# Low halves of the MLP weights on VectorE, two edge batches and 36 scatter columns in the first layer

**Trace summary.** How to read it: one execution, slowest core, us unless ns; L and a number is a source line. 1 busy time by engine, 2 the same in 40 slices (tenths; PEclk the granted TensorE clock), 3 DMA queues, 4 the chain that set the end, 5 groups by cost and what they waited for, 6 DMA issues and landing times.

```text
span 1778.7 us, 20156 instructions
## 1 busy us (share of the span) xinstructions
PE 1650.4 (93%) x7927; PEld 1310.2 (74%) x7927; DVE 1067.0 (60%) x1657; ACT 726.2 (41%) x966; POOL 978.6 (55%) x528
## 2 busy tenths in 40 slices
PE   7999998999899998999987999999999589999987
PEld 6777677888776667888866787877877478887863
DVE  7789877899767888343275434233342566432385
ACT  4636554333454654332313655565555221211112
POOL 3448422467778877677604866676666542424212
PEclk9999999999999999999998999999999799999998
DMA  8952121455422222433506877767775502122001
GB/s 285 242 157 25 1 74 31 124 120 105 96 42 25 1 1 48 95 48 48 180 28 251 287 258 247 270 243 267 257 247 184 164 5 72 48 71 71 1 0 48
DMA packets 147661, 212.06 MB, mean 119 GB/s; under 512 B 43724, under 2 KB 60336, under 8 KB 147472
## 3 DMA queue, kind: packets, MB, share of 16 engines
q1 hardware_dynamic: 98464, 176.96, 30.5%
q0 software_dynamic: 43984, 18.84, 9.1%
q10 hardware_dynamic: 5120, 14.99, 2.7%
HBM read 186.69 MB, written 30.08 MB: 122 GB/s over the span
## 4 chain that ended last, share of the span: by engine, by line
PE 67%; DVE 17%; DMA 5%; ACT 4%; POOL 3%; issue 3%; SPq 0%; DVEq 0%; POOLq 0%
PE PS L674 19%; PE PS L676 18%; PE PS L675 18%; PE PS L870 3%; DVE rden L1892 3%; DMA table_w<-edge_add,edge_ix 3%; PE PS L879 2%; PE PS L831 1%; PE PS L892 1%; PE PS L717 1%; POOL slots_x L2516 1%; DMA w_row<-in_edge_weight_dram 1%; DVE h_op L2118 1%; ACT W L1504 1%; DMA table_c<-edge_add,edge_ix 1%
## 5 line engine op out<-in xcount | busy, mean ns | idle before, releaser
L2396 POOL TENSOR_TENSOR W<-raw,W 128x2048 fp32r<-128x2048 f32 x34 | 162.9, 4794 | 262.2 <-ACT W L1250 262.2
L2478 POOL DMA_INDIRECT table_w<-edge_add,edge_ix x128 | 211.2, 1650 | 109.5 <-DMA table_w<-edge_add,edge_ix 69.2
L2478 POOL DMA_INDIRECT table_c<-edge_add,edge_ix x128 | 209.8, 1639 | 71.7 <-DMA table_c<-edge_add,edge_ix 35.4
L674 PE MATMUL PS<-op_b,W 128*128 128x512 f32 x576 | 228.3, 396 | 11.8 <-POOL W L2396 5.8
L675 PE MATMUL PS<-op_b,W 128*128 128x512 f32 x576 | 225.9, 392 | 0.0
L676 PE MATMUL PS<-op_b,W 128*128 128x512 f32 x576 | 225.9, 392 | 0.0
L674 PE MATMUL PS<-W,op_a 128*128 128x512 f32 x480 | 189.0, 394 | 8.5 <-DVE op_a L1920 5.8
L675 PE MATMUL PS<-W,op_a 128*128 128x512 f32 x480 | 188.0, 392 | 0.0
L676 PE MATMUL PS<-W,op_a 128*128 128x512 f32 x480 | 187.8, 391 | 0.0
L2521 POOL TENSOR_TENSOR W<-raw,W 128x2048 fp32r<-128x2048 f32 x30 | 143.4, 4792 | 44.3 <-ACT W L1504 44.3
L1250 ACT ACTIVATE W<-raw 128x2048 fp32r<-128x2048 f32 x40 | 77.0, 1927 | 163.2 <-PE PS L676 128.7
(11 more groups left out here) (436 smaller groups left out, 3783.0 us busy)
## 6 DMA issues: line engine op xcount, KB each, us to landing
raw<-in_L_ffn_w_dram SPq DMA_DIRECT2D x46, 1024.0 KB, 5.5
raw_e<-in_L_ffn_w_dram SPq DMA_DIRECT2D x22, 1024.0 KB, 6.2
raw_v<-in_L_ffn_w_dram SPq DMA_DIRECT2D x22, 1024.0 KB, 5.0
raw<-in_L_mix_W_dram SPq DMA_DIRECT2D x16, 1024.0 KB, 5.5
raw<-table_c SPq DMA_DIRECT2D x10, 1024.0 KB, 5.2
key_row<-key_dram SPq DMA_DIRECT2D x32, 256.0 KB, 4.2
w_row<-in_edge_weight_dram SPq DMA_DIRECT2D x32, 256.0 KB, 5.3
table_w<-zero POOLq DMA_DIRECT2D x4, 1024.0 KB, 11.4
```

The lines of the kernel that those rows point to most:

```text
L674: pe.matmul(ps, lhs_hi, rhs_hi, start=start, stop=False)
L2396: pool.tensor_tensor(lo_at, raw[:, r % 2, :], hi_at.bitcast(F32), ALU.subtract).then_inc(lo_done, 1)
L2478: pool.indirect_dma_start(out=tb, out_offset=bass.IndirectOffsetOnAxis(ap=edge_ix[:, i, c:c + 1].bitcast(U32), axis=0), in_=edge_add[:, i, ...
```

**Starting point.**

- median of 3 runs: 1775.15 us (1770.29 to 1783.46)
- the profiled execution, its span: 1780.46 us, 1778.7 us
- granted TensorE clock: 0.973
- PE busy: 1650.4 us (93%)
- DVE busy: 1067.0 us (60%)
- POOL busy: 978.6 us (55%)
- ACT busy: 726.2 us (41%)
- chain that ended last: PE 67%, DVE 17%, DMA 5%, ACT 4%, POOL 3%

**Reference program.**

```python
xn = _layernorm(x)
h = einsum('nf,ef->ne', xn, L0_gnn_weight)
gnn = segment_sum(edge_weight[:, None] * h[src], dst)      # 16384 edges
y = xn                                                     # the mixer
for i in range(2):
    z = layernorm(y, ln1)
    q, k, v = z @ Wq[i] + bq, z @ Wk[i] + bk, z @ Wv[i] + bv
    y = y + linear_attention(q, k, v, proj[i]) @ Wo[i] + bo
    z = layernorm(y, ln2)
    y = y + gelu(z @ W1[i] + b1[i]) @ W2[i] + b2[i]
x = x + gnn + y
x = x + mixture_of_experts(_layernorm(x))
xn = _layernorm(x)
x = x + second_gnn(xn, src, dst) + second_mixer(xn)
x = x + alu_network(_layernorm(x))
```

**Change tried.** Low halves of `down0.0`, of the first layer's blocks 1 to 3 of both kinds, and of `down1.0` go to VectorE, seven of them in the first layer and one in the second. The low half of `down{l}.0` is made after the second product of the MLP's first block. The first layer takes 8 edge batches ahead of its attention in place of 6, and the second layer begins with batch 29 in place of 27. GpSimd's columns are dealt out anew: 22 in place of 14 before the first MLP, 36 in place of 22 within it, 2 in place of 4 behind wq1, and 20 in place of 24 behind wo1.

```diff
-EARLY_BATCHES = 6
+EARLY_BATCHES = 8
 MLP_BATCHES = 6
-LATE_BATCH = 27
+LATE_BATCH = 29
...
-LO_ON_DVE = [f"{kind}{DEPTH - 1}.{fb}" for fb in range(1, 4) for kind in ("up", "down")]
+LO_ON_DVE = [f"{kind}{l}.{fb}" for l in range(DEPTH) for fb in range(MLP) for kind in ("up", "down") if (kind, fb) != ("up", 0)]
...
                         dve.tensor_tensor(op_a[:, 1, at], G[:, j, :], op_a[:, 0, at].bitcast(F32), ALU.subtract).then_inc(hidden, 1)
+                        if fb == 0 and j == 1:
+                            weight_lo(f"down{l}.0")
...
                     if l:
-                        scatter({"wq": 4, "wk": 2, "wv": 17}[name])
+                        scatter({"wq": 2, "wk": 2, "wv": 17}[name])
...
                 lo(f"wo{l}")
-                scatter(24 if l else 14)
+                scatter(20 if l else 22)
                 lo(f"up{l}.0")
                 if l:
                     scatter(6)
-                lo(f"down{l}.0")
...
-                        scatter(4 if l else (0, 3, 3, 3, 3, 3, 4, 3)[2 * fb + i])
+                        scatter(4 if l else (0, 6, 6, 6, 5, 5, 5, 3)[2 * fb + i])
```

**Predicted.** TensorE, busy 93% of the span, was taken to bound the kernel, so only its waits count: 8.5 + 10 - 2 - 3 - 7 = about 6 us, less a little for unseen slack, gave 1780 us, range 1762 to 1799.

**Effect.** Slower: a run takes 1.6% more time than it did.

The changed kernel takes 1805.8 us (median of 4 runs, 1802.62 to 1809.98) where the kernel before took 1773.45 us beside it. The ratio is 1.0164, with a 95% interval of 1.0132 to 1.0197: slower by 1.6%. So the two traces show 23.5 us of the 32.4 us between the medians, and do not show where the other 8.9 us lie.

The account below looks back on a forecast made before the run.

Parts of the forecast that it names:

- Two batches ahead of the key split: Before the first key split: two more edge batches, where TensorE already waits, cost about 8.5 us in full.
- 33 columns ahead of wq1: GpSimd, first MLP: columns must average 4.5 us for wq1 in time; at 4.8 TensorE waits about 10 us, second layer's start.
- The wait for wk1: TensorE's 5.8 us wait for wk1 falls to about 3, as two fewer columns stand ahead of it.
- The wait for op_a: First MLP: TensorE's 5.8 us wait falls to about 3.6, as down0.0's later low half delays the next edge rows.
- The second layer's last normalization: Second layer: without a 5.61 us stalled operation and a similar one at the last normalization, the chain is some 7 us shorter.

**Why the prediction was wrong.**

The forecast was 1780 us, within 1% of before, with 1799 us as the upper end. The kernel took 1805.8 us.

The main cause of the outcome is that two pieces of work were put ahead of something that TensorE needs. The first is 33 scatter columns on GpSimd ahead of the low half of wq1, the second layer's first weight, for which TensorE then waited 16.7 us: with the first MLP's columns back at 22, 19 of them ahead of wq1, the changed kernel took 1788.2 us, 17.6 us less. The second is two edge batches on VectorE ahead of the first key split (k_B), for which TensorE waits: put alone into the kernel before, they made it 19.5 us slower (1795.5 against 1776.1 us). Of that a part is the delay itself, about 8 us, and the larger part is a clash of a GpSimd subtraction with a VectorE operation on the path, which costs 11.6 us: with that subtraction, for the first attention's output weight wo0, moved two columns later the changed kernel took 1794.2 us. With both repairs it took 1776.6 us, the time of the kernel before (ratio 1.001, 0.9997 to 1.0023).

The sum came to about 6 us more than before; the traces show 23.5 us. Of the some 17 us between, 11.6 are the clash, for which the sum had nothing, and 6.5 the start of the second layer, where it had 10 us of waiting for wq1 less 3 us for wk1 and the traces show 13.5 us.

- **Two batches ahead of the key split, 8.5 us.** Right. The changed trace shifts by 7.5 us there, the four other traces with the two batches by 7.8 to 9.0 us, and TensorE's wait for the split grew from 1.4 to 7.7 us.
- **What follows from that shift was not in the sum.** This is the step that failed first. The sum held the delay of 8.5 us and nothing for what the delayed work would meet. But GpSimd's first ten columns did not shift, and so its subtraction for wo0 began when VectorE still had the key maximum to copy. A VectorE operation on 128x2 values took 3.98 us in place of 0.16, TensorE waited 3.53 us, and the 64 products behind it ran at a granted clock of 0.50 for 13.89 us, 7.25 before. The Trainium skill, on the page "SBUF — State Buffer", section "Who interferes with whom", has it that a VectorE tensor_tensor with both inputs in SBUF contends with GpSimd's reads while tensor_reduce does not; the trace agrees, as the reduction just ahead, which reads a PS tile and overlaps the subtraction too, took its usual 0.67 us while the two-column tensor_tensor took until the subtraction's end.
- **33 columns ahead of wq1, a wait of about 10 us.** The mechanism was right and the size was off. The trace of before showed 5.0 us for a column in the first MLP, and the sum was made with 4.8, with no reason given; they took 4.98 us each, and 0.18 us more over 33 columns is 5.9 us. The wait was 16.7 us. The start was not what was off: with the first column at 321.93 us and TensorE ready for wq1 at 474.69 us, the columns would have been in time at about 4.5 us each, as estimated. The lower clock behind the wait, which the sum left out, cost some 2.8 us more (14 products at a spacing of 0.43 in place of 0.23 us).
- **The wait for wk1, 5.8 to about 3 us.** It fell to 1.5 us, a little better. That the two fewer columns ahead of wk1 did this was not measured by itself; in the kernel before with the batches alone, with its old columns, the wait was gone as well.
- **The wait for op_a, the first MLP's hidden values, 5.8 to about 3.6 us.** Close: 4.3 us remained, by the mechanism given, the later edge rows, for which VectorE waited 8.10 us. The trace gains 1.6 us there.
- **The second layer's last normalization, 7 us shorter.** The changed trace does gain 8.0 us from the second layer's V to its MLP. But it was credited to the low halves, and they do not bring it by themselves: the kernel before with only the eight low halves on VectorE took 1773.2 us (ratio 0.998, 0.995 to 1.001), and in it the subtraction for up1.0 still stalled VectorE for 4.68 us. That stretch took 218.8 us before, 217.8 with the low halves alone, 215.1 with the batches alone, and 210.8 to 210.9 in the changed kernel and the three kernels with its repairs, which share its fewer columns behind wq1 and wo1. So low halves and batches singly bring 1.0 and 3.7 us; that the fewer columns bring the rest was not measured by itself, and that the size came out near is in part luck.

That VectorE is overloaded by eight subtractions of 2.28 us each, another possible cause, falls with the run of the low halves alone, which was no slower than before.

**What to carry to other kernels.**

A delay on one engine moves its work against that of engines which did not shift; look at which operation of the others it will meet, above all a long GpSimd operation beside a short VectorE one on the path. Count work that is put ahead of a needed operation in a program-ordered queue at the measured rate of that same stage, from the moment its own input is there. A wait of a few microseconds on TensorE should be charged with the slower clock behind it: here 6.6 us behind a wait of 3.5 us, and 2.8 us behind one of 16.7 us.

**What was not expected of the hardware.**

A VectorE tensor_tensor on two columns took 3.98 us instead of 0.16 because a GpSimd subtraction of 4.50 us ran beside it. And 3.53 us without work, in a stretch where TensorE was busy for 4.22 of 7.5 us, nearly doubled the time of the next 64 products, from 7.25 to 13.89 us (granted clock 0.50), so that the lower clock cost more than the wait.
